# Attention and expert steps written out in full instead of as engine loops

## The chip, the cores and the metric

The kernel runs on one core of a Trainium2 chip. The metric is the device time of one execution in microseconds; lower is better. The engines are PE (matmuls, with weight loads as PEld), DVE (vector), ACT (activations), POOL (GpSimd) and SP, which issues most DMAs. Each engine runs its own instruction stream; they meet at semaphores.

## The reference

The input `x` is 2 x 2048 x 128, so 4096 tokens of 128 channels. All is float32.

```python
xn = layernorm(x)
# attention in chunks of 64 tokens, 16 heads of 8 channels
q, k, v = split(xn @ w_attn.T);  q, k = rope(q), rope(k)
p = softmax((q @ k.T) / sqrt(8));  attn = (p @ v) @ w_proj.T
# 8 experts, the best 2 for each token
logits = xn @ gate_w + gate_b;  top2 -> softmax weights
ffn = sum over the 2 experts: weight * (gelu(xn @ w1[e] + b1[e]) @ w2[e] + b2[e])
out = x + attn + ffn
```

## The kernel before

The tokens are 32 tiles of 128. The kernel is written engine by engine, with every wait by hand. It goes through these stages:

1. Loads, layernorm, transposes of all tiles and the gate's logits (to about 26 us).
2. The first attention, tiles 0 to 15. DVE works out the routing in the gaps of tiles 0 to 5. When it is done, POOL scatters each token's row twice into `slot_rows` in DRAM (64 indirect DMAs, L397), sorted by expert.
3. The expert steps, 71 of them, one for each group of 128 slots of one expert. SP loads the rows of two steps at a time (`load_slots`, L339) once all scatters have landed (L346), and stores the results (L343). A step is a transpose on PE (L545), four matmuls of the hidden layer (L555), four of the output (L566); ACT does the gelu (L663); DVE copies the expert's weights to a ring (L991, after reading the expert's number into a register, L988), and adds the bias (L1009).
4. The second attention, tiles 16 to 31. POOL gathers the expert results (L423) when all are stored, and DVE adds them, two adds of two tiles in each step (L982).

An attention tile is a pipeline over six steps, so that in one step the engines work on up to six tiles. In the order of DVE: rope products (L904, L908), shuffle (L910), projection added (L918), rotation (L925), normalised output (L932), maximum (L938), reciprocal (L944), subtraction (L951), widening (L959), sum (L967). On PE: queries and keys (L475), scores in two halves (L483), values (L497), transposed probabilities (L509), output (L523), projection (L531), transposed reciprocals (L535). On ACT: masked keys (L632), exponential (L654) and copies.

The order of all this is one function, `everything` (L242), which PE, ACT and DVE each call with their own steps. The first six tiles of each attention (`HEAD`), the last steps of each pipeline, the first 12 expert steps and the last 7 are written out; steps of neighbouring stages are interleaved there. The middle of each stage goes through `steady` (L230), which makes a loop of the engine: two tiles a pass for tiles 6 to 15 and 22 to 31, four steps a pass for expert steps 12 to 63. In a loop the step number is a register expression, so that addresses (`bass.ds(n, ...)`) and the values that waits compare with are made from registers; ring positions are fixed by the place in the pass. SP has loops of its own (L355, L367), and POOL has none; neither uses `steady`.

Of the kernel before, what the change touches and what calls it, by code (L numbers as in the profile page):

```python
# [83 lines left out]
def build(nc, x, w_attn, w_proj, gate_w, gate_b, w1, b1, w2, b2, consts, out):  # L84
    with ExitStack() as ctx:
# [143 lines left out]

        def steady(eng, step, first, end, unroll):  # L230

            assert (end - first) % unroll == 0
            with eng.Fori(0, (end - first) // unroll, 1) as i:
                for b in range(unroll):
                    step(i * unroll + (first + b), (first + b) % RING, lambda s: True)

        def tail(step, end, first, count):

# [3 lines left out]
        def everything(eng, attention, experts, second_attention, between):  # L242

            for k in range(HEAD):
                attention(k, k % RING, lambda s: k - s >= 0)
                between(k)
            steady(eng, attention, HEAD, HALF, 2)
            k = 0  # L250
            for i, share in enumerate(HEAD_SHARES):
                tail(attention, HALF, HALF + i, 1)
                for k in range(k, k + share):
                    experts(k, k % RING, lambda s: k - s >= 0)
                k += 1
            steady(eng, experts, EXPERTS_HEAD, SLOT_TILES - EXPERTS_TAIL, RING)
            k = SLOT_TILES - EXPERTS_TAIL
            for i in range(HEAD):
                for k in range(k, k + TAIL_SHARES[i]):
                    tail(experts, SLOT_TILES, k, 1)  # L260
                k += TAIL_SHARES[i] > 0
                second_attention(HALF + i, (HALF + i) % RING, lambda s: i - s >= 0)
            steady(eng, second_attention, HALF + HEAD, TILES, 2)
            tail(second_attention, TILES, TILES, LAG)
# [6 lines left out]
        RING = 4  # L271
# [773 lines left out]
```

## Time and profile before

| | |
|---|---|
| median of 3 runs | 400.01 us (399.5 to 402.55) |
| profiled execution | 401.68 us |
| its span | 399.9 us |
| instructions in its trace | 11100 |
| busy in the span | PE 333.8 us, weight loads 273.2, DVE 311.1, ACT 257.2, POOL 132.6 |
| mean granted TensorE clock | 0.89 of 2.4 GHz |
| DMA | 48680 packets, 32.42 MB |

The span is the time from the first to the last instruction in the profile. The shares are averages over stages with different limits, so the stages are read one by one. Weight loads overlap matmuls. Register, branch and semaphore instructions do not count as busy; where an engine waited for nothing that the profile shows, the idle time is put down to "issue".

### The profile page before, as it was taken

The page shows a single profiled execution, that of the slowest core. Times are in us where ns is not written, and L with a number is a line of the kernel's source. Part 1 is how long each engine was busy: PE and PEld are TensorE (multiplying, and loading weights), DVE is VectorE, ACT ScalarE, POOL GpSimd, SP SyncE. Part 2 cuts the span into 40 slices and gives each one's busy share as a digit, 9 for nine tenths or more (in the row PEclk, how much of TensorE's full clock was granted, in tenths as well). Part 3 has the DMA queues.
Part 4 walks back from the last instruction along what each step waited for, and adds up shares of the span by engine and source line. Part 5 has one row for each costly group of instructions (what it writes and reads, how often), then busy time and mean ns, then how long its engine had stood idle before and what let it go on. Part 6 is the DMA issues. An engine that isn't in the chain of part 4 may idle for free. (4 is left out here: it accounts for less than half of the span.)

```text
span 399.9 us, 11100 instructions
## 1 busy us (share of the span) xinstructions
PE 333.8 (83%) x3456; PEld 273.2 (68%) x3456; DVE 311.1 (78%) x765; ACT 257.2 (64%) x783; POOL 132.6 (33%) x147
## 2 busy tenths in 40 slices
PE   0877797898899167999999999999878968888973
PEld 0764565665656066999999999999845646555652
DVE  5879998899899345666666666666588999899896
ACT  3823746666757234777887788788696675656571
POOL 3500027777777700000000000000005777777720
PEclk9995866889689759999999999999997899688698
DMA  8999991111111111222222222223101233222212
GB/s 234 195 161 122 262 256 55 55 53 49 50 53 53 46 35 40 55 68 66 66 78 66 66 70 75 66 66 80 41 15 41 54 80 78 65 78 65 64 51 68
DMA packets 48680, 32.42 MB, mean 81 GB/s; under 512 B 4080, under 2 KB 45456, under 8 KB 48656
## 3 DMA queue, kind: packets, MB, share of 16 engines
q1 hardware_dynamic: 44560, 23.69, 27.2%
q0 software_dynamic: 4096, 8.43, 7.5%
q8 instruction: 13, 0.21, 0.2%
q14 instruction: 11, 0.09, 0.1%
HBM read 16.37 MB, written 15.73 MB: 80 GB/s over the span
## 5 line engine op out<-in xcount | busy, mean ns | idle before, releaser
L423 POOL DMA_INDIRECT sb_xn<-slot_results,sb_pos x32 | 30.4, 950 | 172.7 <-DMA slot_results<-sb_ys 163.3
L663 ACT ACTIVATE sb_hT<-t_ps,sb_wl 128x128 f32<-128x128 f32 x252 | 72.0, 368 | 24.3 <-PE t_ps L555 24.3
L632 ACT ACTIVATE sb_km<-sb_rot,sb_consts 128x128 f32<-128x128 f32 x128 | 40.9, 390 | 67.2 <-DVE sb_rot L925 67.2
L397 POOL DMA_INDIRECT slot_rows<-sb_xn,sb_pos x64 | 62.4, 975 | 57.0 <-DVE sb_late L858 37.9
L991 DVE COPY sb_wl<-sb_expert_weights 128x1156 f32 x71 | 54.2, 764 | 34.4 <-issue 34.4
L566 PE MATMUL y_ps<-sb_wl,sb_hT 128*128 128x128 f32 x504 | 66.7, 275 | 0.0
L555 PE MATMUL t_ps<-sb_xsT,sb_wl 128*128 128x128 f32 x504 | 66.6, 275 | 0.0
L566 PEld LDWEIGHTS y_ps<-sb_wl,sb_hT 128*128 128x128 f32 x504 | 61.3, 192 | 0.4 <-ACT sb_hT L663 0.4
L555 PEld LDWEIGHTS t_ps<-sb_xsT,sb_wl 128*128 128x128 f32 x504 | 61.2, 192 | 0.0
L483 PE MATMUL s_ps<-sb_km,sb_rot 32*64 32x256 f32 x512 | 51.1, 474 | 5.3 <-ACT sb_km L632 2.6
L509 PEld LDWEIGHTS t_ps<-sb_consts,sb_probs 128*128 128x128 f32 x256 | 35.4, 169 | 15.6 <-issue 15.3
L938 DVE TENSOR_REDUCE sb_mx<-s_ps 128x16 f32<-128x1024 f32 x32 | 39.0, 1218 | 7.8 <-PE s_ps L483 7.7
L509 PE MATMUL t_ps<-sb_consts,sb_probs 128*128 128x128 f32 x256 | 44.5, 330 | 0.2 <-ACT sb_probs L654 0.2
L651 ACT COPY sb_probsT<-t_ps 128x1024 f32<-128x1024 f32 x32 | 32.4, 1013 | 11.3 <-PE t_ps L509 10.9
L967 DVE TENSOR_REDUCE sb_sm<-sb_probs 128x16 f32<-128x1024 f32 x32 | 38.7, 1211 | 0.0
L951 DVE TENSOR_TENSOR sb_probs<-s_ps,sb_mx 128x1024 f32<-128x1024 f32 x32 | 37.9, 1186 | 0.1
L654 ACT ACTIVATE sb_probs<-sb_probs 128x1024 f32<-128x1024 f32 x32 | 33.9, 1060 | 2.9 <-DVE sb_probs L951 2.8
L423 POOL DMA_INDIRECT sb_got<-slot_results,sb_pos x32 | 30.5, 953 | 9.7 <-issue 9.7
L676 ACT ACTIVATE sb_ys<-sb_ys,sb_slot_w 128x128 f32<-128x128 f32 x71 | 30.1, 424 | 0.0
L497 PEld LDWEIGHTS v_ps<-sb_wv,sb_xv 128*128 128x128 f32 x128 | 20.1, 224 | 14.1 <-issue 14.1
L535 PE MATMUL m_ps<-sb_consts,sb_rexp 128*128 128x128 f32 x32 | 10.6, 332 | 21.8 <-DVE sb_rexp L959 21.8
L523 PE MATMUL y_ps<-sb_probsT,sb_vbd 128*32 128x64 f32 x1024 | 24.5, 246 | 3.8 <-DVE sb_yT L932 3.8
(109 smaller groups left out, 500.4 us busy)
## 6 DMA issues: line engine op xcount, KB each, us to landing
slot_rows<-sb_zeros SPq DMA_DIRECT2D x1, 4644.0 KB, 36.8
sb_xs<-slot_rows SPq DMA_DIRECT2D x36, 129.0 KB, 2.2
slot_results<-sb_ys SPq DMA_DIRECT2D x35, 128.0 KB, 1.8
sb_expert_weights<-in_L_ffn_w SPq DMA_DIRECT2D x1, 2048.0 KB, 40.7
sb_expert_weights<-in_L_ffn_w SPq DMA_DIRECT2D x8, 256.0 KB, 5.9
out<-sb_acc SPq DMA_DIRECT2D x16, 128.0 KB
sb_acc<-in_L_attn_x SPq DMA_DIRECT2D x3, 384.0 KB, 5.4
slot_rows<-sb_xn,sb_pos POOLq DMA_INDIRECT x64, 2.3
```

Of the source, the lines that this page charges most:

```text
L397: pool.indirect_dma_start(xg_dram, bass.IndirectOffsetOnAxis(ap=pos[:, k, t:t + 1], axis=0), xn[:, t, :], None).then_inc(scattered[h], 16)
L423: pool.indirect_dma_start(got[k][:, t, :], None, yg_dram, bass.IndirectOffsetOnAxis(ap=pos[:, k, t:t + 1], axis=0)).then_inc(gathered[m % ...
L483: mm = pe.matmul(s_ps[cs, NJ * g:NJ * (g + 1), :], rot[gs, a, 0, cs], km[gs, a, :, cs], start=True, stop=True)
L509: mm = pe.transpose(t_ps[:, s, :], pr[:, b, 2 * s:2 * s + 2, :].rearrange("p h k -> p (h k)"), ident)
L555: mm = pe.matmul(hidden_bank(n, a, f), wl[:, (u - 1) % RING, f * P:(f + 1) * P], xsT[:, a, :], start=True, stop=True)
L566: mm = pe.matmul(result_bank(n)[:, 0, :], hT[:, b, f, :], wl[:, (u - 2) % RING, W_2 + f * C:W_2 + (f + 1) * C], start=(f == 0), stop=(f == ...
L632: ins = act.activation(km[:, b, j, :], rot[:, b, 1, :], ACT.Copy, scale=kc[:, K_MASK + j:K_MASK + j + 1])
L663: ins = act.activation(hT[:, a, f, :], hidden_bank(n, a, f), ACT.Gelu, bias=wl[:, (u - 1) % RING, W_B1 + f:W_B1 + f + 1])
L938: dve.tensor_reduce(mx[:, :], s_ps[:, :, :], AX.X, ALU.max).then_inc(max_done, 1)
L951: dve.tensor_tensor(pr[:, a, :, :], s_ps[:, :, :], mx[:, :].rearrange("p (h a) -> p h a", a=1).to_broadcast([P, NJ * NG, CHUNK]), ALU.subt ...
L967: dve.tensor_reduce(sm[:, :], pr[:, b, :, :], AX.X, ALU.add).then_inc(sum_done, 1)
L991: dve.tensor_copy(wl[:, u:u + 1, :], wall[:, bass.ds(e, 1), :]).then_inc(wl_ready, 1)
```

## The change

`steady` no longer makes a loop: it calls the step once for every number in its range, with plain integers. PE, ACT and DVE get the same steps in the same order, with constant addresses and constant values to wait for, and no loop counter and branch. The ring position is `n % RING` instead of the place in the pass, which is the same number (for the attention loops, which turn over two tiles, only its last bit is used). The argument `unroll` stays but is not used.

```diff
         def steady(eng, step, first, end, unroll):
 
-            assert (end - first) % unroll == 0
-            with eng.Fori(0, (end - first) // unroll, 1) as i:
-                for b in range(unroll):
-                    step(i * unroll + (first + b), (first + b) % RING, lambda s: True)
+            for n in range(first, end):
+                step(n, n % RING, lambda s: True)
```

## Rows read from the trace of the kernel before

**Rows 1.** The page: busy time of PE, and the granted clock in 40 slices.

```profile
PE 333.8 (83%) x3456; PEld 273.2 (68%) x3456; DVE 311.1 (78%) x765; ACT 257.2 (64%) x783; POOL 132.6 (33%) x147
...
PEclk9995866889689759999999999999997899688698
```

**Rows 2.** Busy time by stage: stretch, its length, engines, PE's clock, DMA, GB/s.

```profile
168.00:271.00 103.00, 103.00 (x926) 103.00 (x925) 67.82 (x164) 82.63 (x326) 0.00 (x0) 1.00 0.25 69
...
320.00:381.00 61.00, 52.24 (x614) 35.09 (x616) 57.16 (x129) 37.47 (x92) 46.06 (x50) 0.83 0.28 73
```

**Rows 3.** Instructions of line 233, the loop: ns min/median/max, first and last start.

```profile
L233 DVEq COMPARE_BRANCH  x23: 50/56/72, 76.7 to 383.9; - x23
...
L233 PEldq COMPARE_BRANCH  x23: 76/208/243, 77.9 to 383.5; - x23
```

**Rows 4.** Timeline, first attention loop: start, us, engine, instruction, idle before it.

```profile
90.53 0.71 PE L475 MATMUL qk_ps<-sb_xnT,sb_wqk 128*128 x4 [0.24 <-issue]
...
91.36 0.42 DVE L904 TENSOR_TENSOR sb_rope_products<-qk_ps,sb_rope_table 128x256 f32<-128x256 f32 x1 [0.34 <-PE qk_ps L475]
...
97.00 0.41 DVE L904 TENSOR_TENSOR sb_rope_products<-qk_ps,sb_rope_table 128x256 f32<-128x256 f32 x1
```

**Rows 5.** Who waited for whom: us in total, times, longest.

```profile
PE qk_ps L545 <- DMA sb_xs<-slot_rows: 10.9, 1, 10.9
```

**Rows 6.** Instructions of line 397, the scatters.

```profile
L397 POOL DMA_INDIRECT slot_rows<-sb_xn,sb_pos x64: 957/962/1492, 57.4 to 138.4; - x64
```

**Rows 7.** Busy time: one pass of the expert loop, one step behind it.

```profile
186.88:194.46 7.58, 7.58 (x70) 7.58 (x69) 5.00 (x13) 6.09 (x25) 0.00 (x0) 1.00 0.25 70
...
273.77:275.66 1.89, 1.89 (x19) 1.89 (x18) 1.34 (x4) 1.52 (x7) 0.00 (x0) 1.00 0.21 58
```

**Rows 8.** Timeline of the second attention, tiles 20 to 26.

```profile
314.20 1.22 DVE L938 TENSOR_REDUCE sb_mx<-s_ps 128x16 f32<-128x1024 f32 x1
...
320.49 1.22 DVE L938 TENSOR_REDUCE sb_mx<-s_ps 128x16 f32<-128x1024 f32 x1
...
329.92 0.71 PE L475 MATMUL qk_ps<-sb_xnT,sb_wqk 128*128 x4 [0.24 <-issue]
...
339.23 1.22 DVE L938 TENSOR_REDUCE sb_mx<-s_ps 128x16 f32<-128x1024 f32 x1
...
342.46 0.95 PE L475 MATMUL qk_ps<-sb_xnT,sb_wqk 128*128 x4 [0.24 <-issue]
...
346.75 1.23 DVE L938 TENSOR_REDUCE sb_mx<-s_ps 128x16 f32<-128x1024 f32 x1 [1.09 <-PE s_ps L483]
...
352.97 1.21 DVE L938 TENSOR_REDUCE sb_mx<-s_ps 128x16 f32<-128x1024 f32 x1
```

**Rows 9.** Busy time and clock there, at full clock and in a slow tile.

```profile
326.48:333.31 6.83, 5.22 (x71) 3.46 (x69) 6.78 (x17) 4.40 (x11) 5.06 (x6) 1.00 0.29 73
...
343.33:346.60 3.27, 3.27 (x21) 1.54 (x20) 2.27 (x9) 1.03 (x4) 2.52 (x3) 0.50 0.39 100
```

**Rows 10.** The page's DMA queues, first instruction queue: packets, MB, share.

```profile
q8 instruction: 13, 0.21, 0.2%
```

**Rows 11.** Instruction queues from 143, 168, 175 and 276 us (to 168, 175, 271, 281).

```profile
q8 instruction: 2, 0.03, 0.5%
...
q8 instruction: 1, 0.02, 1.1%
...
q14 instruction: 1, 0.01, 0.0%
...
q8 instruction: 1, 0.02, 2.1%
```

**Rows 12.** Line 339, the loads of slot rows: us from issue to landing.

```profile
DMA to landing us min/median/max: 2.0/2.2/4.2
```

**Rows 13.** Timeline of the last expert steps.

```profile
276.36 0.38 SPq L339 DMA_DIRECT2D sb_xs<-slot_rows  x1
...
280.58 0.33 PE L545 MATMUL m_ps<-sb_consts,sb_xs 128*128 128x128 f32 x1 [0.96 <-DMA sb_xs<-slot_rows]
```

## The prediction

> **What bounds the kernel now.** I read the page first, then the same counters by stage, then the control instructions of the loops, then the timelines at the places where a loop turns round. The program has three loops on each of PE, DVE and ACT: tiles 6 to 15 of the first attention (two tiles a pass, five passes), expert steps 12 to 63 (four a pass, thirteen passes), tiles 22 to 31 of the second attention (five passes). That is 23 passes, and each ends in a compare-and-branch: a median of 208 ns on PE, 56 on DVE [rows 3]. The stages have different limits. In the expert stage PE is busy for all of its 103.00 us, DVE for 67.82 [rows 2]. In the second attention loop DVE is busy 57.16 of 61.00 us and PE 52.24 at a mean granted clock of 0.83 [rows 2]: DVE sets the pace there, and where the clock is low PE does.
>
> **First attention loop: 0 at the end.** Here the turn is seen. PE's query and key product (L475) of an even tile has 0.24 us of idle put down to issue, and the DVE multiply that needs it (L904) starts 0.34 us late; in the odd tile, with no branch before it, L904 waits for nothing [rows 4]. Four passes turn back, so straight code should take off 4 x 0.34 = 1.4 us at most here. But the stage after it does not start when this one ends. The first expert transpose (L545) waits 10.9 us for a load of slot rows [rows 5], and that load waits for POOL's 64 scatters, issued from 57.4 to 138.4 us [rows 6]. They start from the routing, which runs in tiles 0 to 5, outside the loop, and POOL's program is not touched. So the 1.4 us only make the 10.9 longer. If that cover were gone, the gain would be the 1.4.
>
> **Expert loop: no gain, and a cost for code.** One pass of four steps takes 7.58 us with PE and its weight loads busy throughout, so a step takes 1.895; one step in the straight code behind the loop takes 1.89, also without a gap [rows 7]. PE's queue covers the branch. What the branch, the register arithmetic and the branches of DVE and ACT cost lies under PE's matmuls; without that cover it would be at most 13 x 0.24 = 3 us, but PE has no idle time to give back, so I take 0.
>
> What is added is code that has to be fetched. PE ran 3456 matmuls and as many weight loads [rows 1]. By the kernel an expert step has 17 matmuls and an attention tile 67 as the profile counts them (a float32 product is two records). The repeated passes make 12 x 4 x 17 x 2 = 1632 records in the expert loop and 2 x 4 x 2 x 67 x 2 = 2144 in the two attention loops. The other 3136 are written once, and one DMA queue of kind instruction moved 13 packets of together 0.21 MB [rows 10]: about 241 records a packet, 16 KB each. (I take this queue for PE's: nothing else has that much code.) Written out, the expert loop needs 1632 / 241 = 6.8 packets more and the attention loops 8.9; I expect some 29 instead of 13. From 175 to 271 us, all inside the loop, the trace has no packet of that queue, only one of the other instruction queue [rows 11], so code is not fetched again on each pass.
>
> The price of one packet is seen once. Between 276 and 281 us one was moved [rows 11], where a load of slot rows issued at 276.36 was on its way [rows 13]; the loads take 2.2 us as a median and 4.2 at most [rows 12], and at 280.58 PE has 0.96 us of idle that this load ended [rows 13]. In the straight expert code from 143 to 168 us two more packets of that queue passed and a fourth at the loop's entry, with no such wait [rows 11]. So the cost of a packet in this stage lies between 0 and 1.0 us, and PE, which has no slack, hands it to the end. The bounds are 0 and 6.8 us; I take one in four, 6.8 x 0.25 x 1.0 = 1.7 us, as the nearest rows have it.
>
> The Trainium skill ("Runtime: NRT & Kernel Launch", section "Instruction fetch mechanics") says that the sequencer streams long code by itself and that crossing a block is mostly hidden. By that rule the 1.7 would be 0. The trace agrees for three packets of four; that the hidden ones are all is the second rival below.
>
> In the attention loops the 8.9 packets have no load beside them that PE waits for, and the gathers of POOL run ahead of the adds that use them: 0 there, and for the smaller packets of the other instruction queue too.
>
> **Second attention loop: a small gain through the clock.** At full clock the turn is hidden. L475 of tile 24 again starts with 0.24 us of idle, but the two combine adds of DVE (L982) stand between it and L904, and DVE is busy 6.78 of the 6.83 us around it [rows 8, 9]. A tile of straight code takes 320.49 - 314.20 = 6.29 us, one of the loop at full clock 352.97 - 346.75 = 6.22 [rows 8]. So nothing is gained in these. Three tiles (25, 27, 29) are slower, the first of them 346.75 - 339.23 = 7.52, so 1.30 more [rows 8]. There the granted clock is 0.50, the 1.2 GHz level, with PE busy throughout and DVE waiting 1.09 us for the scores [rows 8, 9]. Each of the three falls of the clock came just after a turn of the loop: PE had waited for DVE and then idled 0.24 more before L475 at 342.46, which ran at the lower level for most of its 0.95 us [rows 8].
>
> Two things follow. In a slow tile PE's chain from L475 to the scores is the path, so taking the turn away brings 0.24 (PE's idle) to 0.34 (what it cost L904 in the first loop): 0.3 for each. And a fall may not come at all, which brings 1.30. Whether it comes is not settled by the trace: in the straight code PE idles as long per tile, since DVE sets the length of the tile, only in one piece instead of two. The bounds are three falls left, 3 x 0.3 = 0.9 us gained, and none left, 3 x 1.30 = 3.9. I take two left: 2 x 0.3 + 1.30 = 1.9 us, nearer to the low end, since the idle time as such stays.
>
> **Sum.** The profiled execution took 401.68 us (span 399.9), 1.67 above the median of 400.01. Against its own time: 0 + 1.7 - 1.9 = -0.2 us. Carried over to the median: 399.8.
>
> **The rivals.** First, the forecast itself: two small terms of opposite sign, about 399.8.
>
> Second, code is hidden altogether: no packet meets a load, as three of the four seen in the expert stretches did not. Then only the -1.9 is left, 398.1. This is also what the rule of the skill cited above would give.
>
> Third, faster: in addition PE keeps the 2.4 GHz level through the whole second loop, because the idle behind the branch was what tipped it. -3.9 gives 396.1, just under 1% below the median. For it: all three falls follow a turn. Against it: the clock was low in straight code too, as the slices between 30 and 70 us show [rows 1], and PE's idle time per tile is the same.
>
> Fourth, slower, by one mechanism: the code packets of the expert stage delay loads of slot rows. If each costs what that one did, +6.8 - 1.9 = +4.9 us, 404.9. It decides from about six waits of the seven. Against it: a load needs some 2.2 of the 3.8 us between two loads, so not every packet can meet one, and one met late costs less than 1.0.
>
> That the change does not do what it says I leave out: the loop indices in these ranges meet none of the conditions on fixed step numbers, and waits and order are the same.
>
> **How the numbers follow.** About 1%, 4 us, is what a measurement of this kernel can tell from no change (its three runs spread over 3 us). The forecast has 0.45, code hidden 0.25, the clock kept 0.13, loads delayed 0.17. The third case lies at the border; nearly all of it counts as faster, and the fourth lies over it: faster 0.12, same 0.71, slower 0.17. The range goes from the third case, 396.1, to 404.0, where the fourth is left out for the most part.
>
> **What would show it.** Right: no compare-and-branch on PE, DVE and ACT; 27 to 31 packets in the large instruction queue; the 0.24 us before L475 gone, and L904 of the first loop without its wait; L545's first wait longer than 10.9 us by about 1.4; PE still 1.895 us a step; one or two waits of PE for slot rows between 168 and 290 us. Wrong: gaps of PE in the expert stage that no load ends (it would then wait for its own code); a DVE or ACT idle before ordinary instructions; the second loop at more than three slow tiles, or the expert stage longer by over 4 us.

## The result and the profile after

The changed kernel took 400.54 us as the median of 12 executions (398.86 to 403.18), the kernel before 399.51 us beside it (396.99 to 402.98, 12 executions). The ratio is 1.0054, 95% interval 1.0028 to 1.0081: a small loss, some 2.2 us by the ratio, where 0.2 us of gain was forecast. Ratios and intervals here compare the fast executions of both kernels, so they need not equal the ratio of two medians: these differ by 1.03 us, 0.26%. The size of the loss is therefore known to some 1 to 3 us. The profiled execution took 401.73 us against 401.68 of before, so the two profiles hardly differ at the end, and their stages can be set against each other.

First the page of the changed kernel: busy times, the granted clock in 40 slices, and the two instruction queues (packets, MB, share).

```profile
PE 323.3 (81%) x3456; PEld 266.1 (67%) x3456; DVE 309.2 (77%) x764; ACT 257.0 (64%) x783; POOL 133.0 (33%) x147
...
PEclk9995857899998569999999999999988799798996
...
q8 instruction: 28, 0.46, 0.5%
q14 instruction: 22, 0.18, 0.2%
```

The first instruction queue moved 28 packets instead of 13 [rows 10]. PE is busy for 10.5 us less than before [rows 1], which goes with a mean clock of 0.906 instead of 0.89, and yet the end is where it was. The busy times of the two stretches (PE, PEld, DVE, ACT, POOL, then clock, DMA share, GB/s) show the same in small:

```profile
168.00:271.00 103.00, 100.45 (x888) 99.22 (x888) 65.45 (x157) 79.49 (x315) 0.00 (x0) 1.00 0.25 68
320.00:381.00 61.00, 50.23 (x667) 34.05 (x666) 59.68 (x136) 39.04 (x96) 46.07 (x50) 0.92 0.28 75
```

In the expert stretch PE had no idle time before [rows 2]; now it lacks 2.55 us of the 103. In the second attention the clock rose from 0.83 to 0.92 and DVE is busy 59.68 of 61.00 us instead of 57.16. (Lines below the change are two lower now: L545 is L543, L938 is L936.)

The lines of the expert transposes on PE, L543 (ns min/median/max, first and last start in us), give the length of the expert stage: the eight of steps 0 to 7 write `qk_ps`, the 63 of steps 8 to 70 `m_ps`. The first group is the changed kernel's, the second the kernel's before.

```profile
L543 PE MATMUL m_ps<-sb_consts,sb_xs x63: 272/273/329, 164.4 to 286.7; 128*128 128x128 f32 x63
...
L543 PE MATMUL qk_ps<-sb_consts,sb_xs x8: 272/272/444, 143.0 to 162.5; 128*128 128x128 f32 x8
```

```profile
L545 PE MATMUL m_ps<-sb_consts,sb_xs x63: 272/273/329, 165.6 to 284.4; 128*128 128x128 f32 x63
...
L545 PE MATMUL qk_ps<-sb_consts,sb_xs x8: 272/273/444, 143.0 to 163.0; 128*128 128x128 f32 x8
```

Both stages start at 143.0, so nothing of the first attention arrives here. The last step starts at 286.7 instead of 284.4: steps 0 to 70 take 143.7 instead of 141.4 us. Four rows of the waits of the changed kernel (us in total, times, longest) say for what:

```profile
PE qk_ps L543 <- DMA sb_xs<-slot_rows: 17.2, 1, 17.2
...
PEld m_ps L543 <- DMA sb_xs<-slot_rows: 3.7, 5, 1.0
...
PE m_ps L543 <- DMA sb_xs<-slot_rows: 2.4, 4, 0.9
...
DVE sb_ys L1007 <- DMA slot_results<-sb_ys: 1.8, 2, 0.9
```

Behind the first wait, now 17.2 instead of 10.9 us [rows 5], there are five more for slot rows, 3.7 us on the weight loads (before: one). One of them in the timeline, with the load that ended it:

```profile
219.51 0.38 SPq L337 DMA_DIRECT2D sb_xs<-slot_rows  x1
...
223.48 0.14 PEld L543 LDWEIGHTS m_ps<-sb_consts,sb_xs 128*128 128x128 f32 x1 [0.91 <-DMA sb_xs<-slot_rows]
223.49 0.33 PE L543 MATMUL m_ps<-sb_consts,sb_xs 128*128 128x128 f32 x1 [0.72 <-DMA sb_xs<-slot_rows]
```

The load was issued at 219.51 and PE could go on at 223.49, 3.98 us later, where a load takes 2.2 as a median [rows 12]. The DMA view from 219.5 to 223.5 us shows that a large and a small code packet moved meanwhile:

```profile
q8 instruction: 1, 0.02, 2.2%
q14 instruction: 1, 0.01, 0.9%
```

The last of the four rows is a second way in which PE loses time. DVE waits twice for a store of results to free its buffer, and behind each such wait PE's weight loads of the output stand idle for 0.25 and 0.28 us, at steps 26 and 34; the profile names no cause for this idle time. The first of the two:

```profile
198.09 0.29 DVE L1007 TENSOR_TENSOR sb_ys<-y_ps,sb_wl 128x128 f32<-128x128 f32 x1 [0.89 <-DMA slot_results<-sb_ys]
...
198.50 0.86 PEld L564 LDWEIGHTS y_ps<-sb_wl,sb_hT 128*128 128x128 f32 x7 [0.25 <-issue]
```

Last, the second attention: the maximum of tiles 22 to 25 on DVE, and what stood on PE ahead of the one slow tile.

```profile
329.24 1.22 DVE L936 TENSOR_REDUCE sb_mx<-s_ps 128x16 f32<-128x1024 f32 x1
...
335.45 1.21 DVE L936 TENSOR_REDUCE sb_mx<-s_ps 128x16 f32<-128x1024 f32 x1
...
338.16 0.38 PE L533 MATMUL m_ps<-sb_consts,sb_rexp 128*128 128x128 f32 x1 [1.41 <-DVE sb_rexp L957]
...
338.34 1.07 PE L473 MATMUL qk_ps<-sb_xnT,sb_wqk 128*128 128x128 f32 x4
...
342.75 1.23 DVE L936 TENSOR_REDUCE sb_mx<-s_ps 128x16 f32<-128x1024 f32 x1 [0.98 <-PE s_ps L481]
...
348.95 1.21 DVE L936 TENSOR_REDUCE sb_mx<-s_ps 128x16 f32<-128x1024 f32 x1
```

The 0.24 us before L473 are gone. One tile takes 7.30 us (342.75 - 335.45), the others 6.2; before, three were that slow [rows 8]. From tile 16 (293.83, before 291.58) to tile 31 (384.94, before 385.66) it is 91.11 instead of 94.07 us. But what follows takes 15.0 instead of 14.2 us to the end of the span, since the clock now falls earlier there; first the changed kernel's row, then that of before:

```profile
392.00:396.00 4.00, 2.47 (x37) 1.73 (x37) 2.72 (x11) 0.27 (x1) 0.00 (x0) 0.61 0.22 66
```

```profile
392.00:396.00 4.00, 1.67 (x37) 1.18 (x37) 3.31 (x12) 0.37 (x2) 0.00 (x0) 1.00 0.22 65
```

The balance of the two profiles: 0 to the first expert step, 2.25 us more to tile 16, 2.96 less to tile 31, 0.76 more behind it (by the unrounded times) make 0.05 us; the spans differ by as much.

### The profile page after: what moved, and what is told of

Read it like the earlier page. It is cut to its first block and busy times, and to the rows that moved or that the text cites. A ratio compares the mean times of both kernels' runs of the same rounds, so it can differ in the third digit from the quotient of the medians.

```text
span 399.9 us, 10501 instructions
## 1 busy us (share of the span) xinstructions
PE 323.3 (81%) x3456; PEld 266.1 (67%) x3456; DVE 309.2 (77%) x764; ACT 257.0 (64%) x783; POOL 133.0 (33%) x147
## 5 line engine op out<-in xcount | busy, mean ns | idle before, releaser
L564 PE MATMUL y_ps<-sb_wl,sb_hT 128*128 128x128 f32 x504 | 67.5, 277 | 0.2
L564 PEld LDWEIGHTS y_ps<-sb_wl,sb_hT 128*128 128x128 f32 x504 | 61.9, 194 | 0.9 <-issue 0.5
L481 PE MATMUL s_ps<-sb_km,sb_rot 32*64 32x256 f32 x512 | 47.9, 448 | 4.5 <-ACT sb_km L630 2.6
L936 DVE TENSOR_REDUCE sb_mx<-s_ps 128x16 f32<-128x1024 f32 x32 | 38.9, 1216 | 4.4 <-PE s_ps L481 4.3
L507 PEld LDWEIGHTS t_ps<-sb_consts,sb_probs 128*128 128x128 f32 x256 | 32.6, 159 | 14.1 <-issue 13.8
L507 PE MATMUL t_ps<-sb_consts,sb_probs 128*128 128x128 f32 x256 | 40.9, 311 | 0.2 <-ACT sb_probs L652 0.2
L533 PE MATMUL m_ps<-sb_consts,sb_rexp 128*128 128x128 f32 x32 | 10.9, 339 | 27.0 <-DVE sb_rexp L957 26.9
L1007 DVE TENSOR_TENSOR sb_ys<-y_ps,sb_wl 128x128 f32<-128x128 f32 x63 | 18.4, 291 | 17.3 <-PE y_ps L564 15.5
L495 PEld LDWEIGHTS v_ps<-sb_wv,sb_xv 128*128 128x128 f32 x128 | 18.9, 212 | 13.8 <-issue 13.8
```

Source lines behind the costliest of these rows:

```text
L481: mm = pe.matmul(s_ps[cs, NJ * g:NJ * (g + 1), :], rot[gs, a, 0, cs], km[gs, a, :, cs], start=True, stop=True)
L507: mm = pe.transpose(t_ps[:, s, :], pr[:, b, 2 * s:2 * s + 2, :].rearrange("p h k -> p (h k)"), ident)
L564: mm = pe.matmul(result_bank(n)[:, 0, :], hT[:, b, f, :], wl[:, (u - 2) % RING, W_2 + f * C:W_2 + (f + 1) * C], start=(f == 0), stop=(f == ...
L936: dve.tensor_reduce(mx[:, :], s_ps[:, :, :], AX.X, ALU.max).then_inc(max_done, 1)
```

## The experiments

Theory A: the expert steps written out cost time because code packets delay loads of slot rows, PE having a lead of only one load; the attention steps written out gain a little through the clock. Rivals: the loss comes from elsewhere in the straight code, or a packet costs PE something itself. The expectations speak of a stretch "12 to 63": it runs from DVE's weight copy of step 12 to that of step 63, 96.89 us before and 100.82 after. The twelve steps ahead of it, which are interleaved with the end of the attention, vary between 28.8 and 30.2 us from profile to profile, whichever the kernel. The table has the whole stage instead, PE's transposes of steps 0 to 70, and the stretch from tile 16's maximum to tile 31's, each from one profile.

| run | ratio to before, interval | steps 0 to 70, us | tiles 16 to 31, us | large packets |
|---|---|---|---|---|
| before | 1 | 141.4 | 94.07 | 13 |
| the change | 1.0054 (1.0028 to 1.0081) | 143.7 | 91.11 | 28 |
| 1 attention written out | 0.9963 (0.9927 to 0.9998) | 141.6 | 91.19 | 21 |
| 2 experts written out, PE | 1.0022 (0.9972 to 1.0072) | 142.1 | 92.91 | 19 |
| 3 experts written out, DVE and ACT | 0.9991 (0.9943 to 1.0038) | 140.1 | 96.00 | 13 |
| 4 the change, third pair of buffers | 0.9883 (0.9814 to 0.9952) | 139.7 | 89.59 | 28 |
| 5 loops, deep buffers | 0.9960 (0.9924 to 0.9996) | 139.1 | 95.23 | 14 |
| 6 attention written out, deep buffers | 0.9974 (0.9938 to 1.0010) | 139.7 | 89.27 | 22 |
| 7 the change, deep buffers | 0.9934 (0.9899 to 0.9970) | 139.2 | 90.05 | 28 |
| 8 the change again | one time: 400.56 us (before beside it, one time: 401.38) | 142.8 | 91.89 | 28 |
| 9, 10, 11 the change, code shifted | one time each: 401.80, 399.71, 400.59 us (beside the same 401.38) | 142.2, 142.1, 143.0 | 92.24, 90.46, 91.57 | 28 |
| 12 as run 1 | 0.9958 (0.9917 to 0.9998) | 141.4 | 90.48 | 21 |

**What the transfers show in all fourteen profiles of the table.** From 168 to 288 us 414 loads of slot rows were issued. Of these, 293 had no code packet in flight between issue and landing, and every one landed 2.04 to 2.28 us after its issue. Of the 85 with a large packet in flight 56 took over 2.5 us, up to 4.18; of the 36 with a small one alone four did, up to 2.93. (The counts are the same when only the first 2.2 us behind the issue are looked at, so they do not come from long loads meeting more packets.) Stores of results take 1.77 to 1.80 us without a packet (327 of them), and up to 3.91 with a large one. So a packet does not always delay a transfer, but no transfer was late without one.

**Runs 1 and 12: the attention loops alone.**

```diff
         def steady(eng, step, first, end, unroll):
+            if first != EXPERTS_HEAD:
+                for n in range(first, end):
+                    step(n, n % RING, lambda s: True)
+                return
             assert (end - first) % unroll == 0
```

> Attention steps written out on all three engines, expert steps left as loops. Theory A (the loss sits in the expert stage: code packets of PE hold up loads of slot rows for which PE has under 1 us of slack): the expert stage stays as before, 96.9 us from step 12 to step 63 on DVE's weight copies (100.8 with the change), 13 + 9 = about 22 packets in the large instruction queue, PE waits for a load at most once after step 12; the second attention keeps its gain of 0 to 3 us, so the ratio to before is 0.992 to 1.000. Theory B (straight code is slower to issue wherever it stands): the ratio is near the 1.005 of the whole change or part of it, with the second attention longer than before. In both the first attention ends about 6 us earlier and the wait of the first expert transpose is about 6 us longer, 17 instead of 10.9.

> Once more both attention loops written out and the expert loop kept, for the size of the attention part. In the profiles so far the stretch from tile 16 to 31 takes 92.9 to 96.0 us with the loop and 89.3 to 92.2 without it, 3.7 us less on average; the first time of this kernel was 0.4% less (1.5 us), and beside deep buffers the two did not differ. Theory A (the prediction's 1.9 us, two falls of the clock left of three): ratio 0.993 to 0.998. Rival B (most falls gone, the whole 3.7 us): 0.988 to 0.992. Rival C (the stretch of the profile is no gain at the end): 0.999 to 1.002. All three: tiles 16 to 31 in 89 to 92.5 us, first attention tiles 6 to 15 in 49.1.

Run 1 took 398.52 us (before beside it 400.55), run 12 399.23 (401.36): 0.4% less by the ratios, 1.5 and 1.7 us, as theory A has it. The expert stage as a whole keeps its length (141.6 and 141.4), and the first wait for slot rows grows to 16.0 and 18.9 us, so the first attention gives nothing to the end. One expectation missed: the stretch 12 to 63 is 98.02 and 98.36 us, not 96.9, though the expert loop is unchanged and PE waits for a load at most once. From the first to the last of the thirteen branches of PE's expert loop it is 91.9 us in run 1 and was 91.1 before: one step in each pass takes 1.97 us instead of 1.90. Why is not shown.

**Runs 2 and 3: the expert loop alone, on PE, then on DVE and ACT.** Run 3 has `!=` in place of `==`.

```diff
+            if first == EXPERTS_HEAD and eng.engine == mybir.EngineType.PE:
+                for n in range(first, end):
+                    step(n, n % RING, lambda s: True)
+                return
```

> Only PE's expert steps written out; DVE and ACT keep the expert loop, and all attention loops stay. Theory A: the whole loss is here, 3 to 4 us in the expert stage (about 100 to 101 us from step 12 to 63), ratio 1.006 to 1.010, 13 + 7 = 20 packets in the large instruction queue, four to six waits of PE for a load of slot rows in the stage, each with a packet of that queue inside the load. Theory B: the loss comes with the straight code of DVE and ACT or with attention, ratio 1.000, stage 96.9.

> Only the expert steps of DVE and ACT written out; PE keeps its loop, and all attention loops stay. Theory A: ratio 1.000 (0.998 to 1.002), 13 packets in the large instruction queue, some six more in the small one, whose packets are half as large and too short to use up the slack: stage 96.9 to 97.4 us. Theory B: part or all of the 0.5% is here, stage 98 us or more.

One row of run 2's waits and run 3's instruction queues from 175 to 271 us:

```profile
PEld m_ps L549 <- DMA sb_xs<-slot_rows: 1.6, 2, 1.1
```

```profile
q14 instruction: 8, 0.07, 0.2%
```

With DVE and ACT written out there are eight packets of the smaller kind, no wait of PE in that part, and no loss. With PE written out there are eight large packets from 175 to 271 us, but only two waits, and the ratio is 1.0022 where 1.006 to 1.010 was expected; its interval does not exclude 1. The stretch 12 to 63 is 99.17 us where 100 to 101 was expected, and 96.93 in run 3. (Of the two only run 2 adds large packets, so their queue is PE's, as the prediction took it.) The direction fits theory A, the size missed: how many packets cost something differs, which runs 8 to 11 take up.

**Run 4: the change with a third pair of slot-row buffers.** Each load goes out two steps earlier.

```diff
-        xs = sb("xs", [P, 4, ROW])
+        xs = sb("xs", [P, 6, ROW])
-                sp.wait_ge(slot_w_ready, m * 2 - 2)
+                sp.wait_ge(slot_w_ready, m * 2 - 4)
-                    pe.wait_ge(xs_in[u // 2], (n - u) * 4 + 16)
+                    pe.wait_ge(xs_in[n // 2 % 3], n // 6 * 16 + 16)
```

> The whole change, with a third pair of buffers for slot rows, so that each load is issued two steps (3.8 us) earlier; the code of PE is as long as with the change, 28 packets. Theory A: PE's waits for loads after step 12 are gone though the packets still meet loads, the stage goes back to 96.9 us, and the ratio to before is 0.990 to 0.998, faster than before. Theory B: nothing changes against the change, 1.005, stage 100 us or more.

It took 395.82 us (before beside it 400.55; six executions), below the expected 0.990 to 0.998, and the stretch 12 to 63 is back at 96.90. Its row of busy times in the expert stretch, and the instruction queue from 175 to 271 us:

```profile
168.00:271.00 103.00, 103.00 (x924) 102.86 (x924) 67.39 (x163) 82.29 (x325) 0.00 (x0) 1.00 0.26 71
```

```profile
q8 instruction: 7, 0.11, 0.5%
```

As many packets as in the change, and PE busy for all of the 103 us again, with no wait for slot rows behind the first, though six loads in that part still took over 3 us. So it is the late transfers that cost, and not the fetching of PE's code as such.

**Runs 5 to 7: is it only that earlier loads are good?** Eight slot-row buffers with the same earlier loads, under the old loops (the expert loop over eight steps a pass), with attention written out, and with all written out.

```diff
-        xs = sb("xs", [P, 4, ROW])
+        xs = sb("xs", [P, 8, ROW])
-                sp.wait_ge(slot_w_ready, m * 2 - 2)
+                sp.wait_ge(slot_w_ready, m * 2 - 4)
-                    pe.wait_ge(xs_in[u // 2], (n - u) * 4 + 16)
+                v = n % 8 if isinstance(n, int) else b
+                    pe.wait_ge(xs_in[v // 2], (n - v) * 2 + 16)
```

> The kernel before, all loops kept (the expert loop turns over eight steps instead of four), with eight buffers for slot rows instead of four, and each load issued two steps earlier, as in the run with the third pair of buffers. It asks what earlier loads are worth where no code packets meet them. Theory A (earlier loads only undo the delay by code packets): the kernel before has one wait of PE for slot rows behind the first, 1.0 us near 280, so -1.0 us at most: ratio 0.996 to 1.001; expert steps 12 to 63 at 95.9 to 97, 13 packets in the large instruction queue. Rival B (earlier loads are worth something by themselves, and that is most of what the third pair of buffers brought): ratio 0.988 to 0.993, the expert stage shorter than 95.5.

> The same with both attention loops written out and the expert loop kept. Theory A: the attention part of the change, -0.4%, and the 1.0 us of the last run: ratio 0.992 to 0.997; first wait of PE for slot rows about 16, expert steps 12 to 63 at 95.9 to 97, about 21 packets. Rival B: 0.985 to 0.990.

> The change whole, with the same eight buffers and earlier loads. It repeats the third pair of buffers in another form. Theory A (the code packets of the written-out expert steps are hidden once the loads are early): as the last run within 0.3%, so 0.990 to 0.998; 28 packets, no wait of PE for slot rows behind the first, expert steps 12 to 63 at 96 to 97. Rival C (writing the expert steps out is a gain of its own once nothing waits): below the last run by over 0.5%, expert stage shorter than 95.5. Rival D (packets cost PE something else than the late loads): above the last run by over 0.5%, stage over 98.

Earlier loads bring 0.4% to the kernel before (run 5), 1.6 us with an interval that holds its one wait of 1.0 us, and 1.2% to the change (1.0054 against 0.9934). With them the written-out expert steps cost nothing: run 7 is not above run 6, in time (0.9934 and 0.9974, the intervals overlap) or in the stage (139.2 and 139.7). Rival D falls, and rival B by the stretch (96.72 us, where it wanted under 95.5); rival C, a gain of its own, is not shown either (run 7's stretch is 96.95). For run 7, the queue from 175 to 271 us and the landing of its loads (us from issue):

```profile
q8 instruction: 7, 0.11, 0.6%
```

```profile
DMA to landing us min/median/max: 2.1/2.2/4.1
```

The packets still come and a load still takes up to 4.1 us. It is only no longer waited for. Run 6 did not show the attention gain beside run 5, and its 0.9974 and its stretch of 97.26 us lie just above what was expected; with intervals 0.7% wide that neither confirms nor denies 0.4%.

**Runs 8 to 11: the same code again, and shifted.** Run 8 is the change unedited. Runs 9 to 11 put 8, 16 and 24 dummy transposes ahead of the expert steps.

```diff
                     pe.wait_ge(prod_done, HALF)
+                    for _ in range(8):
+                        pe.transpose(qk_ps[:, 3, :], ident, ident)
```

> The change itself once more, for a second trace of the same code. Theory A (where in the code a block ends sets which load a packet meets, and the order of work is the same each time): again 4 to 6 waits of PE for slot rows behind the first, expert steps 12 to 63 between 99.5 and 102. Rival B (which load is met is chance from execution to execution): another number of waits, 0 to 3 or over 6, at other steps, and another length.

> The change with 8 dummy transposes of a constant into an unused part of a PSUM buffer, on PE, while it waits for the scatters: 16 records more code ahead of the expert steps, a quarter of the records between two loads, with nothing else moved. Theory A (phase of packets against loads): first wait of PE for slot rows unchanged at the end, the same number of packets within 1, but other waits: the number of them between 1 and 7, not at the same steps, and the stretch of expert steps 12 to 63 another by 0.5 us or more (96 to 103). Rival B (the cost is one of the code as such, wherever a packet falls): the stretch within 0.3 of the change's 100.8.

> The same with 16 dummy transposes, 32 records, half of those between two loads. Theory A: again another set of waits, 96 to 103, and not the same length as with 8. Rival B: within 0.3 of 100.8.

> The same with 24 dummy transposes, 48 records, three quarters. Theory A: another set of waits again, 96 to 103. Rival B: within 0.3 of 100.8.

Run 8's waits from 168 to 288 us, and one of them in its timeline:

```profile
PEld m_ps L543 <- DMA sb_xs<-slot_rows: 2.8, 5, 0.9
...
PE m_ps L543 <- DMA sb_xs<-slot_rows: 1.3, 2, 0.7
```

```profile
182.93 0.33 PE L543 MATMUL m_ps<-sb_consts,sb_xs 128*128 128x128 f32 x1 [0.55 <-DMA sb_xs<-slot_rows]
```

Five waits again, but not the same ones. From the weight load of one transpose to that of the next PE takes 1.90 us; over 2.2 us are, by the steps at which they end: in the change 26 (2.22), 34 (2.25), 38 (2.88), 46 (3.02), 54 (2.65), 68 (2.55); in run 8 18 (2.72), 26 (2.45), 32 (2.29), 40 (2.29), 54 (2.33), 62 (2.31), 66 (2.90). All are even, the first step of a load. But four of them do not end a wait for a load: at 26 and 34 in the change, and at 54 and 62 in run 8, the gap stands ahead of the output matmuls, behind DVE's wait for a store. The places are the same or one load apart in most cases, but a step of 2.9 or 3.0 us in one execution is an ordinary or slightly long one in the other, and the stretch 12 to 63 is 99.65 us against 100.82. So theory A holds for the number and roughly for the rhythm, rival B for which wait is long. The shifted kernels share a pattern of their own, 26, 52 and 60 in all three (2.59, 2.31, 2.46; 2.45, 2.68, 2.21; 2.43, 2.85, 2.88), with nothing over 2.2 from 28 to 50: code placed otherwise does meet other loads. But 8, 16 and 24 transposes did not give three patterns, and their 99.10, 99.24 and 100.40 us overlap the two executions of the change, so what a shift is worth is not settled. All five lie 2.2 to 3.9 us above the 96.89 of before, on average 2.95, and 1.65 on average above runs 1 and 12, which have the same attention code and keep the expert loop. The times of these four executions do not show the loss by themselves: their mean is 400.67 us, the one execution of before beside them took 401.38. Run 11's waits show more of the second way of being late:

```profile
DVE sb_ys L1009 <- DMA slot_results<-sb_ys: 4.5, 5, 1.2
PEld m_ps L543 <- DMA sb_xs<-slot_rows: 2.4, 3, 0.9
...
PE y_ps L564 <- DVE sb_ys L1009: 1.1, 3, 0.4
```

Stores of results are held up too: DVE, which needs their buffer, waits 4.5 us in five pieces, and PE's output matmuls (L564) wait 1.1 us for DVE.

## Why the prediction was wrong

**The step that failed** is the price of the code in the expert loop: "I take one in four, 6.8 x 0.25 x 1.0 = 1.7 us, as the nearest rows have it". The mechanism was the right one, with its direction, but one wait in four packets was too few. Seven packets came from 175 to 271 us, as forecast. From 168 to 288 us there were nine, and PE waited for five loads, 3.7 us on its weight loads, where the kernel before has one such wait of 1.2. The stretch of the loop, 12 to 63, is 3.9 us longer in this profile. Outside the stretch this profile won 1.7 us back: the one wait that the kernel before had near 280, 1.0 us, is now 0.4, and the first twelve steps lie differently in their scatter; so tile 16 comes 2.25 later. Two signs named in the prediction went against it: five waits instead of one or two, and two gaps of PE's weight loads that no load ends, those behind the late stores. I had weighed a sample of four packets, three of them without harm, as if it settled the share; and stores are no term of the sum at all.

By the times the term is larger still. The change stands at 1.0054 and its attention part at 0.9963 and 0.9958, which leaves 0.94%, 3.8 us, for the expert part (an estimate; with the three intervals, some 2 to 5 us). So the sum got its sign wrong: -1.6 of attention and what is left for the code make +2.2, not -0.2. The fourth rival (4.9 us more, six or seven waits) had the sign right, but its number was too high.

How large the term is stays open all the same, since three measures of it differ. Run 2, PE's expert steps alone, is 0.9 us slower, with an interval from 1.1 us faster to 2.9 slower. And in the five profiles of this code (the change, runs 8 to 11) the whole expert stage is 0.7 to 2.3 us longer than before, 1.3 on average. There PE waited for 20 loads where 45 large packets came, nearly one in two, but 0.65 us for each (12.9 us on the weight loads in all) and not 1.0. Share and price missed in opposite directions: 0.29 us a packet against the forecast's 0.25. So the traces bear out where the loss arises, but not all of the size that the times give it.

The Trainium skill ("Runtime: NRT & Kernel Launch", section "Instruction fetch mechanics") calls the crossing of a block mostly hidden. For PE's own fetching the runs agree: run 4 moves the same packets and PE has no gap from 168 to 271 us. For the loads beside the packets the cost was not hidden: five waits, 3.7 us, in the change.

**The carry-over to the median** is the second weak step. The sum was made against one execution and moved to the median one to one. Against that execution it was near: 401.73 measured, 401.68 - 0.2 forecast. That nearness is partly luck: the loop's stretch cost more than forecast and the rest of the stage gave some of it back. Against the times it was not near. The profiled execution of before lies 2.2 us above the median of before beside the change (399.51), that of the change 1.2 above its own (400.54), so the two profiles hide a difference that the medians have. Single executions of one kernel differ by 4 to 6 us here, and both terms differ from one to the next (the stretch 12 to 63 was 2.2 to 3.9 us longer). How much of the 3.8 us is such scatter stays open; the interval of the change alone is 1.1 to 3.2 us.

**First attention loop: 0 at the end.** Right; its cover was far larger than needed. The loop's turn and slow tiles went: the granted clock, which before has 8, 9, 6 and 8 tenths in the slices from 80 to 120 us [rows 1], has 9 in all four. In the profile after, tiles follow at 5.5 us and L902 waits for nothing:

```profile
90.22 1.22 DVE L936 TENSOR_REDUCE sb_mx<-s_ps 128x16 f32<-128x1024 f32 x1
...
93.88 0.41 DVE L902 TENSOR_TENSOR sb_rope_products<-qk_ps,sb_rope_table 128x256 f32<-128x256 f32 x1
...
95.75 1.21 DVE L936 TENSOR_REDUCE sb_mx<-s_ps 128x16 f32<-128x1024 f32 x1
```

Tiles 6 to 15 took 49.10 us instead of 53.94, so 4.8 us less and not 1.4; the 10.9 us of L545's wait grew to 17.2 and swallowed all of it.

**Expert loop: no gain from the turn itself.** Right against the kernel before, whose passes hide the turn (in runs 1 and 12 a pass of the same loop takes 0.07 us more): behind the waits the steps stay at 1.90 us (181.95 to 183.85 to 185.75).

**Second attention: -1.9 us.** Near. One slow tile was left instead of the two assumed, -3.0 us to tile 31, and 0.8 us went back when the clock fell behind the last tile: -2.2 in the profiles; -1.5 and -1.7 in the times of runs 1 and 12.

**The count of packets**, 29 forecast, is 28.

## What to carry to other kernels

Writing a loop out is not free where code is fetched beside loads with little lead: count the packets that it adds, and look how much later than its median a load may land before an engine waits. Look at the stores in the same way. Here a third pair of buffers turned the change from 1.0054 into 0.9883 of the time before (eight buffers: 0.9934), faster than both kernels. Whether the expert steps are worth writing out even then is not shown: the intervals of both overlap those of the attention loops alone (0.9963, 0.9958). And where an expected cost and an expected gain are of one size, the sign is not known until the share of harmful cases has been seen more than once.

## What was not expected of the hardware

- Two executions of identical code lost 3.7 and 2.8 us to loads delayed beside code packets, each in five pieces; the longest step was 46 in one and 66 in the other.
- The clock's falls in the second attention do not need the loop's turn: in straight code one came after PE had idled 1.41 us in one piece (338.16; granted clock 0.51 from 338.2 to 345.2 us). With the loop the stretch from tile 16 to 31 took 92.9 to 96.0 us in four profiles, without it 89.3 to 92.2 in ten. That is more than the 0.4% that the times of runs 1 and 12 show; where the rest goes, beyond the 0.8 us behind the last tile, stays open.
- Stores are late beside code packets as loads are: up to 3.91 us instead of 1.8. In runs 10 and 11 DVE waited 4.2 and 4.5 us for stores from 168 to 288 us, and PE's output matmuls 0.3 and 1.1 us for DVE. What holds a transfer up inside the DMA engines no row here shows.
- A pass of the same expert loop takes 0.07 us more in runs 1 and 12 than before, though only the attention code ahead of it and behind it differs.
